# An AdaLN transformer block on eight cores: another order of work, and another split between the engines, in front of the first exponential

### What does this kernel compute?

```python
mod = (silu(c) @ wmod).reshape(1, 6, 1, -1)              # sa, ca, ga, sb, cb, gb
h = layernorm(x) * (1 + ca) + sa                         # (x - mean) / sqrt(var + eps)
qkv = (h @ W_qkv).reshape(1, 2048, 16, 64, 3)
weights = softmax(q @ k.T / 8)                           # per head
x = x + ga * ((weights @ v) @ W_out)
h = layernorm(x) * (1 + cb) + sb
x = x + gb * moe(h)                                      # gate, top 2 of 8, silu(h W1) * (h W2) @ W3
```

### Which lines change?

Before the first exponential of the attention:

- SiLU of the condition is computed as c / (1 + exp(-c)), the exponential on ScalarE and three operations on VectorE, so one table set (logarithm and exponential) is loaded at the start; the load of a second set is gone. `c_wide` is filled during step 1.
- The logarithm and exponential of an inverse root stay on ScalarE, and come ahead of the modulation; the Newton step moves from VectorE to GpSimd (seven small operations for each chunk). The normalising is split anew, with ScalarE taking part.
- The second copy (`stage`) and the subtraction of transposed tokens are gone. The low part of the values, `zv_low`, is now made chunk by chunk and transposed by TensorE, and ScalarE copies it out as `zt_low`: 16 more transposes.
- TensorE does 11 and 5 matmuls of constants into an unused bank, at the start and before the first key weights. The weights `bk0` and `m0` come after the first maxima; eight maximum units, not nine, stand before step 0; and q1, the low parts 2 and 3, the later modulation and m1 stand within steps 0 and 1.
- In a step's scores the product with `q_low` comes first, and the wait for the maxima's row stands behind it. The second norm's small root at the end has one wait less. The DMA of the first query weights is issued one place earlier.

```diff
-START_UNITS = UNITS_H + 1
-UNITS_BY_STEP = [3] + [4] * 5 + [3] * 2 + [2] * (STEPS - 8)
+START_UNITS = UNITS_H
+UNITS_BY_STEP = [4] * 6 + [3] * 2 + [2] * (STEPS - 8)
...
-NORM_BY = [["dve", "pool", "pool", "pool"]] * (KEY_CHUNKS - 1) + [["dve", "dve", "pool", "pool"]]
+NORM_BY = [["pool", "pool", "pool", "dve"]] + [["dve", "dve", "act", "act"]] * 2 + [["dve", "dve", "pool", "act"]]
...
-START_FILLS = {"mods": 0, "bk_first": 4, "m_first": 5, "own": 2, "bk0": 1, "q0": 7, "z0": 0, "m0": 3, "z1": 1, "mods2": 6,
-   "z2": 2, "z3": 3, "q1": 6, "m1": 7}
-BETWEEN = {2: "z2", 3: "z3", 6: "q1"}
-START_AUX = (AUX, AUX + 1, START_FILLS["q0"])
-LATER = {1: "q2", 2: "bk1", 3: "m2", 4: "bv0", 5: "bv1", 9: "vo0", 12: "q3", 13: "m3", 15: "q4", 16: "vo1", 17: "vo2",
+START_FILLS = {"mods": 0, "bk_first": 4, "own": 2, "m_first": 5, "z0": 0, "q0": 7, "z1": 1, "z2": 2, "bk0": 6, "z3": 3,
+   "low0": 0, "m0": 6, "low1": 2, "q1": 6, "low2": 7, "low3": 7, "mods2": 7, "m1": 7}
+START_AUX = (AUX, AUX + 1)
+IDLE_BANK, IDLE_WORK = START_FILLS["z3"], (11, 5)
+LATER = {2: "q2", 3: "bk1", 4: "m2", 5: "bv0", 6: "bv1", 9: "vo0", 12: "q3", 13: "m3", 15: "q4", 16: "vo1", 17: "vo2",
 20: "q5", 21: "q6", 23: "vo3", 24: "q7"}
...
+    values_low(n)
...
-act.preload_act_table_set("silu_and_others")
+act.preload_act_table_set("natural_log_exp_and_others")
 act.wait_ge(c_in, 16)
-act.activation(silu_c[:, 1:2], silu_c[:, 0:1], ACT.Silu).then_inc(silu_c_ok, 1)
-act.wait_ge(silu_c_ok, 1)
-act.wait_ge(consts, 1)
-act.activation(c_wide[:, :], ones[:, :], ACT.Copy, scale=silu_c[:, 1:2]).then_inc(c_wide_ok, 1)
+act.activation(silu_c[:, 1:2], silu_c[:, 0:1], ACT.Exp, scale=-1.0).then_inc(exp_c_ok, 1)
...
-act.preload_act_table_set("natural_log_exp_and_others")
+def normalise(n):
+    act.wait_ge(chunk_steps, CHUNK_OPS * (n + 1))
+    for t in [t for t in norm_tiles["act"] if t // 4 == n]:
+        act.activation(z_aug[:, t, 1:P], x[:, t, 1:P], ACT.Identity, bias=shift[:, t:t + 1], scale=rstd[:, t:t + 1]
+                       ).then_inc(normed["act"], 1)
+def turned_tokens(n):
+    act.copy(zt_high[:, BANK * n:BANK * (n + 1)], filled_by(f"z{n}")).then_inc(act_took, 1)
+def turned_lows(n):
+    act.copy(zt_low[:, BANK * n:BANK * (n + 1)], filled_by(f"low{n}")).then_inc(act_took, 1)
+def values_high(n):
+    for by, tiles in norm_tiles.items():
+        act.wait_ge(normed[by], len([t for t in tiles if t < 4 * (n + 1)]))
+    act.wait_ge(consts, 6)
+    act.wait_ge(zv_high_ok, n)
+    act.copy(zv_high[:, 4 * n:4 * n + 4, :], z_aug[:, 4 * n:4 * n + 4, :]).then_inc(zv_high_ok, 1)
...
 act.wait_ge(consts, CONST_EPS)
 chunk_root(0)
+modulation()
 act.wait_ge(zeroed, 1)
 key_weights(slice(0, 1), filled_by("bk_first")[:, 0:P], act_took)
 chunk_root(1)
-query_key_weights(slice(0, 1), filled_by("m_first")[:, 0:2 * P], act_took)
 bank = filled_by("own")
 act.activation(a_own[:, :], bank[:, 0:OWN], ACT.Identity, bias=mods[:, 0:1], scale=mods[:, 1:2]).then_inc(act_took, 1)
+query_key_weights(slice(0, 1), filled_by("m_first")[:, 0:2 * P], act_took)
 chunk_root(2)
+turned_tokens(0)
+normalise(1)
+chunk_root(3)
+start_queries(0)
+turned_tokens(1)
+normalise(2)
+turned_tokens(2)
+values_high(1)
 key_weights(slice(1, 4), filled_by("bk0")[:, 0:3 * P], act_took)
-start_queries(0)
-chunk_root(3)
-def turned_tokens(n):
-    act.copy(zt_high[:, BANK * n:BANK * (n + 1)], filled_by(f"z{n}")).then_inc(act_took, 1)
-def stage(n):
-    act.copy(staging(n), start_bank(f"z{n}")).then_inc(staged, 1)
-turned_tokens(0)
+normalise(3)
+turned_tokens(3)
+values_high(2)
+turned_lows(0)
 query_key_weights(slice(1, 2), filled_by("m0")[:, 0:2 * P], act_took)
-turned_tokens(1)
-stage(0)
-bank = filled_by("mods2")
-act.copy(mods[:, 2:3], bank[:, 0:1])
-act.add(mods[:, 3:4], bank[:, 1:2], 1.0)
-act.copy(gate_rows[:, :], bank[:, P:3 * P]).then_inc(act_took, 1)
-stage(1)
-for n in range(2, KEY_CHUNKS):
-    turned_tokens(n)
-    stage(n)
-for by, tiles in norm_tiles.items():
-    act.wait_ge(normed[by], len(tiles))
-act.wait_ge(consts, 6)
-start_queries(1)
-act.copy(zv_high[:, :, :], z_aug[:, :, :]).then_inc(zv_high_ok, 1)
-query_key_weights(slice(2, 4), filled_by("m1"), act_took)
+values_high(3)
+turned_lows(1)
 def take_later(work):
...
     act.wait_ge(scored, s + 1)
-    if s < 2:
-        act.wait_ge(zt_low_ok, 2 * (s + 1))
-    else:
+    if s >= 2:
         wait_low(act, s - 2)
     act.activation(probs[:, s % 2, :], psum[:, SCORE + 2 * (s % 2):SCORE + 2 * (s % 2) + 2, :]
                    .rearrange("p a n -> p (a n)"), ACT.Exp, scale=DH ** -0.5).then_inc(expd, 1)
+    if s == 0:
+        start_queries(1)
+        turned_lows(2)
+    elif s == 1:
+        turned_lows(3)
     act.wait_ge(expd, s + 1)
     if s >= SLOTS:
         act.wait_ge(valued, s - SLOTS + 1)
     act.copy(p_high[:, s % SLOTS, :], probs[:, s % 2, :]).then_inc(high_ok, 1)
+    if s == 1:
+        act.activation(c_wide[:, :], ones[:, :], ACT.Copy, scale=silu_c[:, 1:2]).then_inc(c_wide_ok, 1)
+        later_modulation()
+        query_key_weights(slice(2, 4), filled_by("m1"), act_took)
...
+def normalise_chunk(n):
+    dve.wait_ge(chunk_steps, CHUNK_OPS * n + 6)
+    for t in [t for t in norm_tiles["dve"] if t // 4 == n]:
+        normalise(z_aug, t, x, slice(1, P)).then_inc(normed["dve"], 1)
...
 for n in range(KEY_CHUNKS):
-    if n + 1 < KEY_CHUNKS:
-        dve.wait_ge(x_in[n + 1], 16)
-    for k in range(CHUNK_ROOT_STEPS):
-        chunk_roots(n, k)
-        if n + 1 < KEY_CHUNKS:
-            statistics((4 * (n + 1) + k,), x)
-        elif k == 0:
-            take_low(0)
-    if n + 1 < KEY_CHUNKS:
-        means(1 + 4 * (n + 1), range(4 * (n + 1), 4 * (n + 1) + 4)).then_inc(mv_ok, 1)
-    dve.wait_ge(root_steps, CHUNK_ROOT_STEPS * (n + 1))
-    tiles = slice(4 * n, 4 * n + 4)
-    dve.scalar_tensor_tensor(out=shift[:, tiles], in0=mv[:, tiles, 0], scalar=-1.0, in1=rstd[:, tiles],
-                             op0=ALU.mult, op1=ALU.mult).then_inc(shift_ok, 1)
+    tiles = range(4 * n, 4 * n + 4)
+    dve.wait_ge(x_in[n], 16)
+    statistics(tiles, x)
     if n == 0:
+        dve.wait_ge(exp_c_ok, 1)
+        dve.tensor_scalar(silu_c[:, 1:2], silu_c[:, 1:2], 1.0, None, ALU.add).then_inc(silu_steps, 1)
+        dve.wait_ge(silu_steps, 1)
+        dve.reciprocal(silu_c[:, 1:2], silu_c[:, 1:2]).then_inc(silu_steps, 1)
+        dve.wait_ge(silu_steps, 2)
+        dve.tensor_tensor(silu_c[:, 1:2], silu_c[:, 1:2], silu_c[:, 0:1], ALU.mult).then_inc(silu_c_ok, 1)
+    means(n + 1, tiles).then_inc(mv_ok, 1)
+    half_variance(n + 1, slice(4 * n, 4 * n + 4))
+    if n == 0:
+        dve.wait_ge(chunk_steps, CHUNK_OPS - 1)
         for t in range(QT):
             normalise(z_own, t, x, slice(0, P)).then_inc(norm_own, 1)
-    for t in [t for t in norm_tiles["dve"] if t // 4 == n]:
-        normalise(z_aug, t, x, slice(1, P)).then_inc(normed["dve"], 1)
+        normalise_chunk(0)
 def maximum(u):
...
+for n in range(1, KEY_CHUNKS):
+    normalise_chunk(n)
 for u in range(START_UNITS):
     maximum(u)
+take_low(0)
+dve.wait_ge(dve_took, 1)
 negative_rows(0)
...
         low_part(dve, "dve", s - 1)
+    if s == 1:
+        take_low(1)
...
+def keep_busy(times):
+    for _ in range(times):
+        pe.matmul(psum[:, IDLE_BANK, 0:P], ident[:, :], ones[:, :], start=True, stop=True)
+pe.wait_ge(consts, 3)
+keep_busy(IDLE_WORK[0])
 pe.wait_ge(wmod_in[0], 16)
 pe.wait_ge(silu_c_ok, 1)
 bank = fill("mods")
...
+keep_busy(IDLE_WORK[1])
 bank = fill("bk_first")
 pe.wait_ge(act_took, act_takes.index("mods") + 1)
 pe.wait_ge(wk_in[0], 16)
 scaled_weights(bank, range(1), wk, cmat_k).then_inc(filled, 1)
-bank = fill("m_first")
...
+def turn_lows(n):
+    bank = fill(f"low{n}")
+    pe.wait_ge(zv_low_ok, n + 1)
+    for t in range(4 * n, 4 * n + 4):
+        ins = pe.transpose(bank[:, P * (t % 4):P * (t % 4 + 1)], zv_low[:, t, :].bitcast(F32), ident[:, :])
+    ins.then_inc(filled, 1)
...
                         start=True, stop=True)
     ins.then_inc(filled, 1)
-later_modulation()
-for u in range(START_UNITS):
-    if u in BETWEEN:
-        what, n = BETWEEN[u]
-        if what == "q":
-            start_queries(int(n))
-        else:
-            turn_tokens(int(n))
-    maximum(u)
+maximum(0)
+maximum(1)
+turn_tokens(2)
+maximum(2)
+maximum(3)
+bank = fill("bk0")
+pe.wait_ge(wk_in[1], 16)
+scaled_weights(bank, range(1, 4), wk, cmat_k).then_inc(filled, 1)
+turn_tokens(3)
+maximum(4)
+maximum(5)
+turn_lows(0)
+bank = fill("m0")
+pe.wait_ge(wq_in[1], 16)
+query_key_weights(bank, range(1, 2)).then_inc(filled, 1)
+maximum(6)
+maximum(7)
+turn_lows(1)
 turn_maxima(0)
-bank = fill("m1")
-pe.wait_ge(aux_taken, START_UNITS)
-query_key_weights(bank, range(2, 4)).then_inc(filled, 1)
 def scores(s, n):
...
+    if s < 2 and n == 0:
+        pe.wait_ge(act_took, act_takes.index(("low0", "low1")[s]) + 1)
     elif n == 0:
         pe.wait_ge(expd, s - 1)
+    if 2 <= s < KEY_CHUNKS and n == 0:
+        pe.wait_ge(act_took, act_takes.index(f"low{s}") + 1)
```

(143 more changed lines are left out.)

37 lines of the change are left out of this document (5 added, 32 removed).

### Where does the old version spend its time?

The page is one execution under the profiler, slowest core; times in us unless marked ns, Lnnn a source line. Parts: engine busy times, 40 slices in busy tenths (PEclk is TensorE's granted clock), DMA queues, the critical chain, the costliest instruction groups (busy, mean ns, idle before and its releaser), DMA issues.

```text
span 285.4 us, 5087 instructions; the slowest of 8 cores (284.1 to 285.4 us)
## 1 busy us (share of the span) xinstructions
PE 267.3 (94%) x1427; PEld 226.5 (79%) x1427; DVE 208.5 (73%) x384; ACT 178.0 (62%) x226; POOL 86.5 (30%) x113
## 2 busy tenths in 40 slices
PE   1497999989999999999999999999999999998986
PEld 1285789978878888888888888888888899996766
DVE  4587865686878668868888888889888544566871
ACT  2676665555665675576556766666666677754661
POOL 5268576760000000000000699999500000000210
PEclk9999999999999999999999999999999999999999
DMA  5950000000000000000039100000000000000000
GB/s 154 240 105 3 0 0 2 0 4 0 0 2 1 0 2 1 0 2 0 0 92 288 65 0 3 0 0 3 1 0 2 1 0 2 0 3 0 0 5 20
DMA packets 3875, 7.16 MB, mean 25 GB/s; under 512 B 620, under 2 KB 2440, under 8 KB 3464
## 3 DMA queue, kind: packets, MB, share of 16 engines
q1 hardware_dynamic: 3848, 6.84, 8.7%
HBM read 6.69 MB, written 0.13 MB: 24 GB/s over the span
## 4 chain that ended last, share of the span: by engine, by line
PE 87%; DMA 3%; DVE 3%; issue 3%; ACT 2%; SPq 1%; DVEq 0%; ACTq 0%
PE psum L1179 11%; PE psum L1314 10%; PE psum L1313 10%; PE psum L1315 10%; PE psum L1345 10%; PE psum L1346 10%; PE psum L1355 10%; DMA wk<-wk_dram 3%; PE psum L1108 3%; PE psum L1253 2%; PE psum L1096 2%; PE psum L1102 1%; DVE max_parts L842 1%; PE psum L1241 1%; PE psum L1430 1%
## 5 line engine op out<-in xcount | busy, mean ns | idle before, releaser
L842 DVE TENSOR_REDUCE max_parts<-psum 128x1 f32<-128x512 f32 x128 | 86.7, 689 | 33.9 <-PE psum L1179 31.1
L667 ACT ACTIVATE probs<-psum 128x1024 f32<-128x1024 f32 x63 | 64.8, 1028 | 63.9 <-PE psum L1315 62.6
L356 DVE TENSOR_TENSOR p_low<-probs,p_high 128x1024 fp32r<-128x1024 f32 x58 | 74.8, 1289 | 10.3 <-ACT p_high L672 9.5
L672 ACT CAST p_high<-probs 128x1024 fp32r<-128x1024 f32 x63 | 66.3, 1053 | 8.8
L1313 PE MATMUL psum<-q_high,zt_high 128*128 128x512 f32 (+1 forms) x160 | 59.8, 373 | 0.0
L1314 PE MATMUL psum<-q_low,zt_high 128*128 128x512 f32 (+1 forms) x160 | 55.7, 348 | 0.0
L1315 PE MATMUL psum<-q_high,zt_low 128*128 128x512 f32 (+1 forms) x160 | 55.6, 348 | 0.0
L1345 PE MATMUL psum<-p_high,zv_high 128*128 128x512 f32 (+1 forms) x160 | 53.4, 347 | 0.0
L1346 PE MATMUL psum<-p_high,zv_low 128*128 128x512 f32 (+1 forms) x160 | 53.4, 347 | 0.0
L1179 PE MATMUL psum<-zt_high,q_high 128*128 128x512 f32 x128 | 51.0, 401 | 1.7 <-DVE max_parts L842 1.3
L1355 PE MATMUL psum<-p_low,zv_high 128*128 128x512 f32 (+1 forms) x160 | 40.4, 350 | 0.0
(11 more groups left out here) (146 smaller groups left out, 287.6 us busy)
## 6 DMA issues: line engine op xcount, KB each, us to landing
w<-w_dram SPq DMA_DIRECT2D x3, 1024.0 KB, 10.7
x<-x_dram SPq DMA_DIRECT2D x4, 256.0 KB, 4.0
wv<-wv_dram SPq DMA_DIRECT2D x1, 512.0 KB, 11.0
wout_pairs<-wout_dram SPq DMA_DIRECT2D x2, 256.0 KB, 9.7
wmod<-wmod_dram SPq DMA_DIRECT2D x1, 256.0 KB, 8.8
wk<-wk_dram SPq DMA_DIRECT2D x1, 256.0 KB, 9.4
wq_t<-wq_t_dram SPq DMA_DIRECT2D x1, 256.0 KB, 10.1
wk<-wk_dram SPq DMA_DIRECT2D x1, 192.0 KB, 8.6
```

Source lines behind the costliest of these rows:

```text
L356: engine.tensor_tensor(p_low[:, s % SLOTS, :], probs[:, s % 2, :], p_high[:, s % SLOTS, :].bitcast(F32), ALU.subtract).then_inc(low_ok[by], 1)
L667: act.activation(probs[:, s % 2, :], psum[:, SCORE + 2 * (s % 2):SCORE + 2 * (s % 2) + 2, :] .rearrange("p a n -> p (a n)"), ACT.Exp, scal ...
L672: act.copy(p_high[:, s % SLOTS, :], probs[:, s % 2, :]).then_inc(high_ok, 1)
L842: dve.tensor_reduce(max_parts[:, g % 2, n:n + 1], aux_bank(work), AX_X, ALU.max).then_inc(aux_taken, 1)
```

### How fast was the old version?

| | before |
|---|---|
| median of 3 runs | 287.08 us (286.75 to 287.26) |
| the profiled execution's own time | 286.95 us |
| its span, slowest core (6) | 285.4 us; the eight cores 284.1 to 285.4 |
| granted TensorE clock, by core | 1.0 (0.999 on core 6) |
| busy of the span | PE 267.3 us (94%), DVE 208.5 (73%), ACT 178.0 (62%), POOL 86.5 (30%) |
| shares of the chain that ended last | PE 87%, DMA 3%, DVE 3%, issue 3%, ACT 2% |

### Did it help?

Slower: a run takes 4.3% more time than it did.

| | before | after |
|---|---|---|
| median of 4 runs | 287.07 us (286.75 to 287.26) | 299.56 us (297.97 to 300.56) |
| ratio | | 1.0431, 95% interval 1.0384 to 1.0478 |
| the profiled execution's own time, and its span | 286.95, 285.4 us | 300.56, 298.2 us |
| spans of the eight cores | 284.1 to 285.4 us | 293.5 to 298.2 us |
| mean granted TensorE clock, by core | 0.999 to 1.0 | 0.960 to 0.982 |

The change is slower by 12.4 us (the ratio, times 286.8 us; the medians are 12.5 us apart). The first value matmul comes 10.3 us later and the median core's span is 10.2 us longer (285.0 to 295.2), so on the median core the loss is complete by step 2 and the rest of the kernel takes as long as before; the slowest core adds the rest.

A forecast was written before the change was run, and what follows sets the result against it. TensorE was taken to bound the kernel from step 0, a latency chain before it. Front -2.3, moved work +3.6, holes +3.0, idle time -1.0, about 1 regained later: +2.3 us, so 289.4 us, range 286.4 to 291.4.

The forecast's parts named there:

- step 1 opens a hole: Step 1: TensorE waits some 3 us for `c_wide`, under 1 us of it filled, then 0.8 us for a shared bank.
- What such a hole costs: Step 1: the holes were priced at about 3 us in all, with no term for the clock.
- the front ends 2.3 us sooner: Before step 0: roots ready 2 to 3 us sooner, ScalarE delaying the last reductions about 1.5 us; step 0 at about 24.9 us.
- The work moved behind step 0, its holes and the idle time that takes some of it in: From step 0 on: some 3.6 us more TensorE work, about 3 us of holes, less 1.0 us absorbed by earlier idle time.
- about 1 us comes back later: Later in the kernel: about 1 us regained in small waits.
- The sum: Whole kernel: -2.3 + 3.6 + 3.0 - 1.0 = +3.3 us, less about 1 regained: +2.3 us.
- its way to the other side: Strongest case for faster: step 0 at 22 us, hole half as long, 285.8 us; faster was given 0.20.

### Why was the prediction wrong?

The main cause of the measured outcome: TensorE got waits in front of the attention and in its step 1, and lost the high clock behind them; the clock alone is 5.8 of the 12.4 us. Two edits that touch nothing of the new roots, the new normalising or the new low parts take 9.4 of the 12.4 us away: the front's waits filled with matmuls of constants, and two small pieces of TensorE work (the later modulation and the weights m1) put back ahead of step 0. With both the ratio to the kernel before is 1.0102, against 1.0431 for the change. And the kernel before with only these two pieces moved into step 1 has the ratio 1.0239 and is 6.9 us slower.

The prediction was 289.4 us (286.4 to 291.4) and slower at 0.71. The direction held; the size was short by a factor of five (2.3 us forecast, 12.4 measured). Step by step:

- That step 1 opens a hole (a wait of TensorE) of some 2 us on `c_wide`, which ScalarE fills only behind the exponential, a copy and the rounding copy, and a second one of 0.8 us on a shared bank: right. The trace has 2.3 and 0.7 us.
- What such a hole costs: the step that failed. The prediction priced it as its own length, and it had no term for the clock, in step 1 or in front of step 0. But the granted clock fell behind it to 0.5, which is 1.2 of 2.4 GHz: the second half of the later modulation took 0.93 us instead of 0.55, m1 2.04 instead of 1.10, and each piece of the scores 0.21 instead of 0.12, until 48 us. In front of step 0 the same had happened: on the slowest core the clock stood at 0.50 to 0.53 from 16 to 28 us. With matmuls of constants in the waits of both places, which take no other work away, the change took 293.84 us instead of 299.56 (ratio 1.023), so the clock was worth 5.8 us. The Trainium skill, "TensorE: Matmul & The Clock Gate", section "HAM oscillation — how this bites in real kernels", describes this pattern for a kernel that waits on DMA between bursts of matmuls: the clock is gated down in the wait and the next burst starts slow. This trace agrees, with waits on ScalarE of 1.5 to 2.3 us in the place of the DMA.
- That the front ends 2.3 us sooner: wrong. The roots came early and the reductions started at 17.50 us, where the prediction had put them. But it let ScalarE delay them by 1.5 us only. They had gaps of 6.27 us on the slowest core, and still 3.30 us with the clock kept up and the two pieces back in front (17.60 to 26.06 us for 5.16 us of work). Step 0 of the median core started at 27.97 us against 26.74 before; with the waits filled at 26.17 us. The lead was 0.6 us at best, 1.7 short of the forecast. With the last chunk's normalising moved ahead in ScalarE's order, the cores that kept the clock gained about 1.2 us (1.4 us above the kernel before instead of 2.6); how the rest divides between ScalarE's added work, the transposes, the banks and the arrival of the second chunk's rows wasn't settled. These rows, which the change loads behind the first query weights, landed at 10.07 us on the slowest core, but VectorE waited for them on two of the eight cores only (1.17 and 0.76 us). The order of the loads wasn't tried alone.
- The work moved behind step 0, its holes and the idle time that takes some of it in, 5.6 us together: too small. At the full clock the stretch from step 0 to the first value matmul took 15.0 us against 8.7 before, although the queries of the third group (0.97 us in the chain before) had left it: 7.3 us. With the later modulation and m1 put back in front it took 10.5, so these two and their holes cost 4.5 us, where 4.65 was forecast (0.55, 1.10 and 3.0). The rest, the second group's queries, eight transposes and one maximum, came to 2.8 us. The forecast had 1.96 for them and took off 1.0 for idle time that would take work in; that saving didn't show.
- That about 1 us comes back later: right in size. Behind the first value matmul the median core took 249.4 us with the third group's queries in that part, and 249.6 us before without them.
- The sum reckoned with one core. The cores were alike in the kernel before (284.1 to 285.4 us), and with both edits (287.2 to 287.7), but 293.5 to 298.2 us in the change, since the falls of the clock come at different moments on each, and the time is that of the slowest.

Added up, of the 10.1 us between forecast and result the clock is 5.8, the missing lead 1.7 and the steps 1.7; 0.9 is left over.

One sum of the prediction doesn't add up, though the forecast doesn't rest on it: its way to the other side, with step 0 at 22 us (2.9 us sooner) and the holes half as long (1.5 us less), gives 285.0 us by its own terms and not 285.8.

With the front's waits filled and the two pieces back in front of step 0, 2.9 us remain by the ratio 1.0102. The median core starts step 0 0.8 us later (27.5 against 26.74 us) and takes 1.8 us more from there to the first value matmul (10.5 against 8.7), with the second group's queries, eight of the 16 new transposes (0.44 us for four in the chain after) and one maximum in that stretch and the third group's queries out of it. The saved table load (1.28 us) and the staging copies that went were off the path that ends the front. This last point is argued from the two traces and not tried alone.

### What carries over to other kernels?

Work moved into a dense TensorE loop needs its inputs and its bank ready when the loop gets there: ask of each moved piece which engine produces its last input and what stands ahead of that in the engine's queue. Price a wait of TensorE in a busy stretch at its length and the slow work that follows it (from step 0 to the first value matmul the median core took 18.6 us in the change, and 15.0 with the clock kept up: 3.6 us on top of holes of 3.0), and read the granted clock beside the busy share, since slow matmuls look like work. Where a wait can't be avoided, constants multiplied into a free bank kept the clock here and won 5.8 us; at the very start, with other waits behind them, they brought nothing (297.26 us without those, 299.56 with them).

### What did the runs show of the hardware?

- Waits of 0.7 to 2.3 us with small bursts of work between them were followed by a granted clock of 0.5 for 5 us and more, although PE was busy in nearly all of that time (4.99 of 5 us from 43 us on). With the waits filled, and the two pieces ahead of step 0, all cores of three executions stayed at 0.999 or more; in a fourth one core was at 0.994.
- The moment differs from core to core in one run of one program: the stretch 20 to 25 us had a clock of 0.50 on three cores, 0.66 to 0.95 on four, and 1.00 on one.
- The record of the clock isn't the whole truth at the start: in the kernel before it says 1.00 from 12 us on, while four transposes take 0.85 us in the chain at 16.9 us and 0.49 at 18.6 us. The Trainium skill, "TensorE: Matmul & The Clock Gate", section "Seeing it yourself", warns that the single records of the clock are unreliable; this trace agrees for the first 18 us, and the durations of equal matmuls are the better witness there.
- Seven small GpSimd operations on four columns took 0.20 to 0.24 us each for the first chunk, and it was 1.2 us from the root of ScalarE to the finished one (6.81 to 8.01 us), against 0.8 us for three on VectorE before (10.37 to 11.17 us).
